# A state-space layer with a ternary feed-forward: other steps for the work between the weighings of the initial state

### What is the reference?

```python
xz = einsum('bld,ed->ble', hidden_states, in_proj_w)       # (2, 4096, 512) -> 2 x 1024
x, z = xz[..., :d_inner], xz[..., d_inner:]
x = silu(causal_conv4(x, conv_w) + conv_b)
x_dbl = einsum('bld,ed->ble', x, x_proj_w)                 # dt rank 64, B 16, C 16
dt, Bm, Cm = split(x_dbl)
dt = softplus(einsum('blr,dr->bld', dt, dt_proj_w) + dt_proj_b)
A = -exp(A_log)
h[t] = exp(dt[t] * A) * h[t-1] + dt[t] * Bm[t] * x[t]      # state (1024, 16)
y = (einsum('bdn,bn->bd', h[t], Cm[t]) + x * D) * silu(z)
out = layernorm(hidden_states + einsum('bld,ed->ble', y, out_proj_w))
W1q, W2q = ternary(W1), ternary(W2)                         # thresholds from mean |W|
return layernorm(out + relu(out @ W1q.T + b1) @ W2q.T + b2)
```

### What does the change do?

Step numbers alone are changed; every operation stays. `u` is a step within a chunk of 24. For the chunks 3 to 7, the eight in-projections move from steps 22, 4, 6, ..., 16 to 20, 22, 4, ..., 14 (the first ones lie in the chunk before), and their convolutions from one step behind each to 3, 4, 5, 7, ..., 15. The dt projections of chunks 2 to 7 begin at step 3 instead of 5, with all that follows them; the halves of the x projection move from steps 0 and 2 to 23 (of the chunk before) and 0. The sum over time that closes at step 15 or 17 comes two steps later instead of three, except in the chunks 0 and 6. Six of the eight absolute sums of the weights move by up to 12 steps. SiLU stays at step 21.

```diff
-PRE_DT_AT = {1: 7, **{m: 5 for m in range(2, OWN + 1)}}
-XZ_AT = {2: (0,) + tuple(range(6, 20, 2)), **{m: (-2,) + tuple(range(4, 18, 2)) for m in range(3, OWN + 1)}}
-PRE_XD_AT = {1: 4, **{m: 0 for m in range(2, OWN + 1)}}
+PRE_DT_AT = {1: 7, **{m: 3 for m in range(2, OWN)}, OWN: 5}
+XZ_AT = {2: (0,) + tuple(range(6, 20, 2)), **{m: (-4, -2) + tuple(range(4, 16, 2)) for m in range(3, OWN)},
+         OWN: (-2,) + tuple(range(4, 18, 2))}
+CONV_AT_U = {m: (3, 4, 5, 7, 9, 11, 13, 15) for m in range(3, OWN)}
+PRE_XD_AT = {1: 4, **{m: -1 for m in range(2, OWN)}, OWN: 0}
...
-CONV_STEP = {s + 1: step for s, step in XZ_STEP.items()}
+CONV_STEP = {s + 1: step for s, step in XZ_STEP.items() if step[0] == 2}
+CONV_STEP.update({when(m, 2, u): (m, i) for m, us in CONV_AT_U.items() for i, u in enumerate(us)})
...
-    XD_STEP[when(_m, 1, _u + (1 if _m == 1 else 2))] = (_m, range(4, NB))
+    XD_STEP[when(_m, 1, _u + (2 if _m == OWN else 1))] = (_m, range(4, NB))
...
-    step = last + (3 if last % SLOTS_PER in (15, 17) or last >= (PRE_CHUNKS - 1) * SLOTS_PER + 1 else 2)
+    step = last + (3 if last % SLOTS_PER in (15, 17) and last // SLOTS_PER in (0, OWN - 2) or last >= (PRE_CHUNKS - 1) * SLOTS_PER + 1 else 2)
...
-ABS_STEP = {s: n for n, s in enumerate((10, 26, 45, 64, 82, 98, 118, 140))}
+ABS_STEP = {s: n for n, s in enumerate((10, 30, 54, 76, 82, 102, 124, 134))}
```

### What does the profiler show before the change?

How to read it: one execution, slowest core, us unless ns; L and a number is a source line. 1 busy time by engine, 2 the same in 40 slices (tenths; PEclk the granted TensorE clock), 3 DMA queues, 4 the chain that set the end, 5 groups by cost and what they waited for, 6 DMA issues and landing times.

```text
span 1464.4 us, 22901 instructions; the slowest of 8 cores (1455.4 to 1464.4 us)
## 1 busy us (share of the span) xinstructions
PE 1333.0 (91%) x8556; PEld 732.8 (50%) x8556; DVE 1237.5 (85%) x1242; ACT 1041.2 (71%) x1684; POOL 543.0 (37%) x486
## 2 busy tenths in 40 slices
PE   7889899999999999999989977999879888689997
PEld 3434334444344444444433335676566665567875
DVE  5687979999989899998997879998889888686754
ACT  3567857868778688786786858889888797771221
POOL 3230211202112122021120258787799888670000
PEclk9969989999999999999999978999989999899999
DMA  5311201111112020110100016343244565110101
GB/s 137 103 33 30 73 15 58 44 52 51 37 37 66 23 64 11 59 51 15 30 1 30 2 45 186 94 118 106 73 137 153 154 198 144 58 44 0 58 15 44
DMA packets 53934, 97.00 MB, mean 66 GB/s; under 512 B 6368, under 2 KB 10592, under 8 KB 53824
## 3 DMA queue, kind: packets, MB, share of 16 engines
q1 hardware_dynamic: 53824, 95.54, 22.1%
HBM read 91.26 MB, written 4.26 MB: 65 GB/s over the span
## 4 chain that ended last, share of the span: by engine, by line
PE 48%; DVE 25%; ACT 9%; issue 9%; POOL 8%; DMA 2%; DVEq 0%; SPq 0%; POOLq 0%; ACTq 0%
DVE pre_p L1641 9%; PE psum L2104 8%; PE psum L2118 8%; PE psum L2036 7%; DVE h L1491 5%; POOL dbu L1039 5%; PE psum L2241 4%; PE psum L2267 4%; PE psum L1970 3%; PE psum L2061 2%; PE psum L1976 2%; PE psum L1860 2%; DVE pre_x L1602 2%; ACT pre_p L1267 2%; ACT ch L1103 2%
## 5 line engine op out<-in xcount | busy, mean ns | idle before, releaser
L1641 DVE TENSOR_TENSOR pre_p<-pre_p,psum 128x2048 f32<-128x2048 f32 x192 | 437.3, 2279 | 66.3 <-ACT pre_p L1267 63.3
L1267 ACT ACTIVATE pre_p<-psum 128x1024 f32<-128x1024 f32 x384 | 372.6, 1024 | 108.9 <-PE psum L2104 107.3
L1491 DVE TENSOR_TENSOR_SCAN h<-psum,carry,dbu 128x512 f32<-128x512 f32 x256 | 316.9, 1271 | 47.6 <-ACT psum L1090 30.1
L1039 POOL TENSOR_TENSOR dbu<-dtx,bb 128x1024 f32<-128x1024 f32 x128 | 303.5, 2371 | 1.4 <-DMA bb<-b_rows 1.0
L2104 PE MATMUL psum<-diag_a,pre_r 32*128 32x512 f32 x1536 | 257.0, 659 | 11.4 <-ACT pre_p L1267 7.5
L1970 PE MATMUL psum<-ident,h 128*128 128x128 f32 x1024 | 164.0, 291 | 55.6 <-ACT ch L1103 30.8
L1090 ACT ACTIVATE psum<-dt,aneg 128x512 f32<-128x512 f32 x256 | 179.8, 704 | 44.8 <-DVE h L1491 42.5
L1103 ACT ACTIVATE ch<-psum,ct 128x256 f32<-128x256 f32 x436 | 184.1, 482 | 37.4 <-PE psum L1970 37.2
L2118 PE MATMUL psum<-pre_p,pre_z 128*32 128x256 f32 x3072 | 196.2, 398 | 15.7 <-DVE pre_p L1641 15.7
L2036 PE MATMUL psum<-pre_xt,win 128*128 128x387 f32 x512 | 189.7, 514 | 12.9 <-DMA pre_xt<-x_pre 4.8
L962 POOL TENSOR_TENSOR pre_e<-pre_e,pre_rounded 128x384 f32<-128x384 f32 x64 | 69.3, 1083 | 352.0 <-ACT pre_e L1259 352.0
(11 more groups left out here) (140 smaller groups left out, 1591.8 us busy)
## 6 DMA issues: line engine op xcount, KB each, us to landing
bb<-b_rows SPq DMA_DIRECT2D x128, 256.0 KB, 3.9
win<-w_in SPq DMA_DIRECT2D x96, 256.0 KB, 2.7
piece<-w SPq DMA_DIRECT2D x8, 1024.0 KB, 6.0
raw<-w SPq DMA_DIRECT2D x8, 1024.0 KB, 7.0
pre_xt<-x_pre SPq DMA_DIRECT2D x7, 774.0 KB, 5.3
wout<-w_out SPq DMA_DIRECT2D x8, 256.0 KB, 5.6
xres<-x_tm SPq DMA_DIRECT2D x2, 1024.0 KB, 7.0
x<-xres SPq DMA_DIRECT2D x2, 1024.0 KB, 6.4
```

The costliest lines, as they stand in the source:

```text
L1039: nc.gpsimd.tensor_tensor(dbu[:, u % 2, :, :], dtx[:, pair(q), :], bb[:, u % BB_RING:u % BB_RING + 1, :].to_broadcast([P, 2, TC]), ALU.mul ...
L1267: nc.scalar.activation(to, ARG_HALF[half], ACT.Exp).then_inc(exp_done, 1)
L1491: nc.vector.tensor_tensor_scan(h[:, H_SLOT[u], j, :], DA[j][:, :], dbu[:, u % 2, j, :], carry[:, c.par, n, i:i + 1], ALU.mult, ALU.add).th ...
L1641: nc.vector.tensor_tensor(weights, weights, dtx_t.unsqueeze(2).broadcast_to([P, 4, NS, ROWS]), ALU.mult)\
```

### How long did it take before?

| | us |
|---|---|
| Time, median of 2 (lowest, highest) | 1529.48 (1464.59, 1594.37) |
| Profiled execution | 1466.13 |
| Its span, slowest core | 1464.4 |
| PE busy, share of the span | 1333.0, 91% |
| DVE busy | 1237.5, 85% |
| ACT busy | 1041.2, 71% |
| POOL busy | 543.0, 37% |

### What did the forecast say?

PE and DVE were taken to alternate as the later engine in the initial state. About 2.5 us saved in each of five periods, 12 us in all, from 1466.1 us gave 1454 us, 1437 to 1470 in 8 of 10 cases.

### Faster or slower?

The edit cost 3.2% of the run time.

The changed kernel takes 1511.65 us (median of 11, 1503.14 to 1616.24), the kernel before 1477.18 us (median of 10, 1464.10 to 1606.26); the ratio is 1.0316, with a 95% interval of 1.0286 to 1.0347: it is slower. Some executions of both were disturbed; they raise the medians and are left out of the ratio.

What follows compares the result with a forecast made beforehand.

Steps and rivals of the forecast that it cites:

- Around steps 10 to 20 DVE is the later engine, so two convolutions and an absolute sum less, 6.2 us, shorten them: Initial state: steps 10 to 23 lose two convolutions, 3.9 us, and mostly an absolute sum, 2.3 us, from DVE's path.
- Steps 20 to 23 gain 5.8 us on PE and turn PE-bound: End of each period: one in-projection and half an x projection come to PE, 5.8 us, making it the later engine.
- Some 2 us saved in a period: Initial state: loads added by fours of steps, taking the later engine of each, give some 2 us saved per period.
- PE will wait perhaps 1 us for SiLU: Step 21: SiLU takes 2.86 us and two table changes; PE comes earlier and waits perhaps 1 us.
- 1.5 us back from the sum that no longer follows an idle PE: Initial state: a weight sum behind PE's 3.26 us idle time takes 3.56 us, elsewhere 1.93; 1.5 us would come back.
- Nothing or little in the other three periods: Initial state: about 2.5 us saved in each of five full periods, nothing or little in the other three.
- the x projection behind SiLU with 20 us: Step 23: PE stalls some 4 us in each of five periods beyond savings, 20 us: 1486 us; slower by over 2%: 0.05.

### Why was the prediction wrong?

I predicted 1454 us, from a period (the 24 steps of one chunk of the initial state) in which PE and DVE take turns as the later engine; the changed kernel is 3.2% slower than the kernel before. The main cause: TensorE (PE) was already busy for 91 of the 94 us of a period, and the change moved its work out of steps where the exponential, or DVE, gives the pace anyway (2, 16 and 18), and into the four steps around SiLU (20 to 23), which went from 16.55 us to 20.42 at the full clock. A second cause came on top: the emptied steps and SiLU left PE pauses, behind which its clock fell to 1.2 GHz (a granted clock of 0.52).

On the slowest core the state took 46.9 us longer, 776.1 to 823.0. With work added in the pauses the clock stayed at 1.00 in three of the five periods concerned, 0.97 and 0.98 in the others, and 24.0 us came back on that core; averaged over the eight cores it was 11.1 of 41.2 us. What remains on the slowest core is 18.6 us in those periods, 6.5 in the first period, and -2.2 in the last two. Of the 18.6 some 7.0 are a wait for weights: with work added in the pauses, the period that has it fell from 105.5 to 98.5 us when the absolute sums went back to their old steps.

The two larger parts of the change, put alone into the kernel before, cost 1.64% (in-projections and convolutions) and 1.66% (x projections and dt chain), the absolute sums 0.12% (-0.01 to 0.26): added up 3.4%, near the 3.2% of all. That these add up so well is in part chance, since the wait for weights comes from two parts together and the earlier sums over time were not tried alone.

- *Around steps 10 to 20 DVE is the later engine, so two convolutions and an absolute sum less, 6.2 us, shorten them.* This step failed. Steps 4 to 15 take 48.5 us in both kernels, with PE busy for 48.1 of them before; steps 16 to 19 take 13.4 us before, with PE busy for 13.2 and DVE for 13.3, and 13.7 after. In the 475 us between 165 and 640 us of the span, DVE's idle time ahead of its product rose from 28.7 to 77.3 us: the work taken off it became idle time, and PE's slower pace added more. The chain of waits ran through DVE there since both were about equally late. One part of the step held: where an absolute sum had stood at step 64, the place counts. With the absolute sums alone moved, steps 48 to 71 fell from 95.5 to 93.4 us on core 0.
- *Steps 20 to 23 gain 5.8 us on PE and turn PE-bound.* Right, but for the sum over time that leaves them, and it is the cost in full: one in-projection (2.95) and half an x projection (2.81) came, one sum over time (1.93) left, 3.8 us in all. At the full clock these steps went from 16.55 to 20.42, by 3.9, in the run with work added in the pauses; on core 1 of the changed kernel itself, where the clock had not fallen there, they took 20.41. All other steps together gave back 0.2.
- *Some 2 us saved in a period*, from taking the later engine of every four steps, is the term that came out with the other sign: at the full clock the period went from 93.7 to 97.4 us, 3.6 us longer. A maximum over four steps hides that a step with nothing on PE but the product for the exponents still takes 2.4 us (step 2 in the trace), since PE, the exponential and the next product run one after the other.
- *PE will wait perhaps 1 us for SiLU.* It waits 2.56 us and another 0.8 inside the next product. The step that holds SiLU takes 7.42 us in both kernels, so this wait cost nothing by its own length, only by the clock behind it.
- *1.5 us back from the sum that no longer follows an idle PE.* In the change as a whole the sign was wrong. Three pauses of 1.26 us, at steps 2, 16 and 18, and the one at SiLU took the place of the one of 3.26; behind step 2 a dt projection took 1.65 us for 0.91 and a sum 3.64 for 1.93, at a granted clock of 0.52. Taken alone the term held: with only the absolute sums moved, that pause shrank to 1.79 us and the sum took 1.93 instead of 3.56. A period of 102.24 us had a mean grant of 0.95 and fell to 97.37, by 4.9 us, when the pauses were filled. The Trainium skill (TensorE: Matmul & The Clock Gate, Terms) takes the penalty as the throttled time multiplied by the share of the clock that is withheld; by that page, as an estimate, 0.05 of 102.24 is 5.1 us, and the trace agrees with its 4.9.
- *Nothing or little in the other three periods*: the first lost 6.5 us, as it too received an in-projection at step 20 and half an x projection at 23 (its steps 20 to 23 went from 20.2 to 26.5 us). The last two gave back 2.2.
- The wait for weights was in no term. One absolute sum, now at step 76, held the in-order transfer queue, and the in-projection at step 78 waited 4.44 us and then ran at 4.43 instead of 2.88; with the absolute sums put back this step fell from 10.2 to 4.1 us. With the absolute sums alone moved in the kernel before there is no such wait (step 78 takes 3.88 us), as there the block is wanted two steps later.

The way to the slower side that the prediction named, the x projection behind SiLU with 20 us, was about half of the truth: with the x projections and the dt chain alone the kernel took 1490.3 us against 1466.0. The in-projections, which it counted among the loads but did not name there, cost as much: 1489.2 us.

My own first explanation fell in part. With sums over time put into the empty steps 16 and 18 the kernel took 1520.0 us: PE then waited 1.88 us for DVE at step 19. In this order of the work the length of those two pauses costs nothing; what they cost is the clock behind them. Not settled is why the clock falls behind some pauses and not behind others: behind step 2 it fell in all five periods on core 0 and in one of five on core 7 of the same execution. In the periods of steps 48 to 71 and 96 to 119 every core shows one of two forms: either step 3 takes 8.4 us instead of 5.2 and step 17 its 5.2, or step 17 takes 6.8 and step 3 its 5.2; the fall stood behind step 2 or behind step 16, never behind both. The whole, which the slowest core sets, did not follow single periods by the us: putting the absolute sums back won 10 us in one period and nothing in all. That was not the clock alone: with work added in the pauses the same move lost 3.0 and 3.6 us in the two periods ahead, on all eight cores, as PE waited 2.32 and 1.99 us behind absolute sums that came back to steps 26 and 64.

### What carries over to other kernels?

Where one engine is busy for 96% of a stretch, count what a move adds to that engine at its new place, and what the old place really gives back; a second engine that shows in the chain of waits may just be equally late. Look, for every step that loses work, at what the engine then does until its next input is ready: if nothing, the step gets no shorter, and on TensorE the clock of what follows can halve, as it did here (0.52 behind a pause of 1.26 us). A load behind a wait in an in-order queue has a deadline of its own, which moves when its user moves.

### What did the runs show of the hardware that I had not expected?

- Added work made a kernel faster. With 21 products of 128x128 more in each of five periods, in steps with pauses of 1.26 and 2.56 us, the kernel took 1499.1 us instead of 1511.65: PE's clock was 1.00 in a period that had 0.95.
- The clock fell behind pauses as short as 1.26 us, in a period in which PE was busy for 95.44 of 102.23 us. It did not fall behind each of them, and the cores of one execution differ in it: 1486.0 us with a mean clock of 0.963 and 1509.9 with 0.940, on the same instructions.
- The switch of ACT's tables costs just its load here: SiLU starts 1.30 us after the start of a load of 1.28, and the first exponential 1.30 us after that of the second. The Trainium skill (ScalarE: Activation LUTs, What ACT_TABLE_LOAD costs) adds a drain of about 1.38 us to each switch. This trace does not show one: the load starts as the exponential ahead of it ends (389.46 and 389.45 us).
